# A graph network kernel: two FFN steps beside each selection step, and the update of the chosen nodes spread over three engines

**Profiler page.** The page is one execution under the profiler, slowest core; times in us unless marked ns, Lnnn a source line. Parts: engine busy times, 40 slices in busy tenths (PEclk is TensorE's granted clock), DMA queues, the critical chain, the costliest instruction groups (busy, mean ns, idle before and its releaser), DMA issues.

```text
span 3547.0 us, 51607 instructions
## 1 busy us (share of the span) xinstructions
PE 2842.3 (80%) x17241; PEld 2529.1 (71%) x17241; DVE 2175.6 (61%) x5133; ACT 1528.3 (43%) x2928; POOL 1725.2 (49%) x1691
## 2 busy tenths in 40 slices
PE   8457777677777767683668999989899899899998
PEld 7246666566666656573567978878788788788887
DVE  9433444444444445664566777877777778777654
ACT  5102222122232224252244655656656556565565
POOL 0466565656666662454554545444545445453200
PEclk9979888889898888695677999999999999999999
DMA  2645454545555452166566776766766767676544
GB/s 91 190 152 175 142 154 144 156 151 158 162 154 160 147 157 76 33 216 184 169 207 206 223 224 204 228 216 207 231 200 226 226 194 235 200 224 212 156 131 138
DMA packets 369271, 625.87 MB, mean 176 GB/s; under 512 B 86045, under 2 KB 237599, under 8 KB 368995
## 3 DMA queue, kind: packets, MB, share of 16 engines
q1 hardware_dynamic: 290659, 407.24, 35.8%
q0 software_dynamic: 75168, 211.78, 21.0%
q10 hardware_dynamic: 3168, 3.42, 0.3%
HBM read 508.86 MB, written 113.37 MB: 175 GB/s over the span
## 4 chain that ended last, share of the span: by engine, by line
PE 34%; DVE 12%; issue 5%; ACT 3%; another core or an unknown queue 2%; DMA 1%; SPq 0%; DVEq 0%; POOL 0%; ACTq 0%
PE PB L116 25%; PE PB L2142 2%; DVE G L2428 2%; PE PB L2115 2%; DVE WGl L2434 2%; PE PB L2117 2%; DVE XR L2596 1%; PE PB L2130 1%; DVE H1l L2584 1%; PE PB L2177 1%; DVE AR L2466 1%; ACT TFm L2353 1%; DVE OT L2406 0%; DVE H2l L2584 0%
## 5 line engine op out<-in xcount | busy, mean ns | idle before, releaser
L2086 POOL DMA_INDIRECT G<-tab,SRCL x784 | 856.3, 1092 | 869.1 <-DVE WGl L2434 649.9
L899 POOL DMA_INDIRECT G<-tab,SRCL x782 | 770.4, 985 | 490.9 <-issue 221.8
L2353 ACT ACTIVATE TFm<-PB,BIA,SCL 128x512 f32<-128x512 f32 (+1 forms) x416 | 312.6, 751 | 342.5 <-PE PB L116 277.3
L931 PE MATMUL PB<-G,OR 128*128 128x257 f32 x782 | 272.5, 434 | 94.6 <-DVE OR L1023 40.0
L116 PE MATMUL PB<-H1h,MW 128*128 128x512 f32 (+1 forms) x832 | 299.0, 403 | 43.4 <-DVE YTMl L2535 25.5
L2280 ACT CAST WGh<-G 128x1056 fp32r<-128x1056 f32 x196 | 210.1, 1072 | 253.5 <-DVE G L2428 142.7
L116 PE MATMUL PB<-MW,H2h 128*128 128x256 f32 x1568 | 300.8, 290 | 13.8 <-DVE H2l L2584 7.6
L116 PE MATMUL PB<-YTMh,MW 128*128 128x512 f32 (+1 forms) x832 | 293.4, 402 | 3.5 <-ACT TF L2318 3.5
L932 PE MATMUL PB<-G,OR 128*128 128x257 f32 x782 | 263.3, 421 | 0.0
L116 PEld LDWEIGHTS PB<-MW,H2h 128*128 128x128 f32 x1568 | 248.0, 193 | 20.8 <-issue 9.3
L2434 DVE TENSOR_TENSOR WGl<-G,WGh 128x1056 fp32r<-128x1056 f32 x196 | 245.6, 1253 | 19.8 <-ACT WGh L2280 11.0
(11 more groups left out here) (345 smaller groups left out, 7910.4 us busy)
## 6 DMA issues: line engine op xcount, KB each, us to landing
MW<-msplit SPq DMA_DIRECT2D x312, 512.0 KB
ord<-OR SPq DMA_DIRECT2D x392, 128.0 KB
OR<-ord SPq DMA_DIRECT2D x196, 256.0 KB
ROW<-relrow SPq DMA_DIRECT2D x196, 128.0 KB
G<-tab,SRCL POOLq DMA_INDIRECT x1566
msplit<-FWs SPq DMA_DIRECT2D x68, 256.0 KB
tab<-ACC SPq DMA_DIRECT2D x7, 896.0 KB, 7.4
resd<-RSG SPq DMA_DIRECT2D x49, 128.0 KB, 2.1
```

The costliest lines, as they stand in the source:

```text
L899: po.indirect_dma_start(b.G[:, u % RU, q, 0:256], None, c.tab0, bass.IndirectOffsetOnAxis(ap=c.SRCL[:, 2 * u + q:2 * u + q + 1].bitcast(U3 ...
L931: pe.matmul(PB[w % 2][:, 0:257], b.OR[:, u % RH, 0, :], b.G[:, u % RU, 0, :], start=first, stop=False)
L2086: po.indirect_dma_start(b.G[:, j % RP, u, :], None, c.tab1, bass.IndirectOffsetOnAxis(ap=c.SRCL[:, 4 * j + u:4 * j + u + 1].bitcast(U32), ...
L2353: a.activation(b.TM[:, m, 0:n], PB[of][:, 0:n], ACT.Relu, bias=b.BIA[:, l, q:q + 1], scale=b.SCL[:, l, q:q + 1]).then_inc(relu, 1)
```

**Timings so far.**

| | us |
|---|---|
| median of three runs (3512.05 to 3535.54) | 3525.65 |
| the profiled execution's own time | 3548.71 |
| its span in the profile | 3547.0 |
| PE busy | 2842.3 (80%) |
| DVE busy | 2175.6 (61%) |
| ACT busy | 1528.3 (43%) |
| POOL busy | 1725.2 (49%) |

**Computes.**

```python
def _L0_ffn_ref(x, attention_mask, wr, br, w1, b1, w2, b2):   # one sequence here, after norming
    weights = (jnp.einsum('bsd,do->bso', x, wr) + br)[..., 0]
    k = max(1, int(CAPACITY * s))
    kk = k - 1
    _, idx = jax.lax.top_k(weights, k)
    sel_idx = idx[:, :kk]                                     # 3124 of 6250 nodes
    sel = jnp.take_along_axis(x, sel_idx[:, :, None], axis=1)
    h = jax.nn.gelu(jnp.einsum('bkd,dh->bkh', sel, w1) + b1)
    y = jnp.einsum('bkh,hd->bkd', h, w2) + b2
    y = y * w_sel[..., None]
    processed = jnp.zeros_like(x).at[batch_idx, sel_idx].set(y)
    return processed + x
...
x = x + _L0_gnn_ref(_layernorm(x), ...)
x = x + _L0_ffn_ref(_layernorm(x)[None], ...)[0]
x = x + _L1_gnn_ref(_layernorm(x), ...)
```

**Modification.** A search step is put after every second FFN step only. The updates behind the search cover groups 0 and 1 on VectorE; for groups 2 to 4 (and in attend for 5 to 10) ScalarE multiplies ACC by WSEL and GpSimd adds to X, where GpSimd did both. The statistics in attend are grouped anew: {2..4}, {5..8}, {9..12} in place of {3..6}, {7..12}.

```diff
--- before.py
+++ after.py
@@ -65,9 +65,9 @@
 RG = 4
 RH = 4
 RL = 3
-EARLY, BESIDE, POOLED = 3, 6, 11
-STATS = {6: 3, 12: 7}
-STATS_AHEAD = {0: (3, 4), 1: (5, 6), 2: (7, 8), 3: (9,), 4: (10,), 5: (11, 12)}
+EARLY, BESIDE, POOLED = 2, 5, 11
+STATS = {4: 2, 8: 5, 12: 9}
+STATS_AHEAD = {0: (2, 3, 4), 1: (5,), 2: (6,), 3: (7, 8), 4: (9,), 5: (10,), 6: (11, 12)}
 PASSES = ((0, 0), (0, 1), (1, 0))
 
 
@@ -612,10 +612,11 @@
                 plan.extend(waiting)
             yield u
 
-    picks = []
+    picks, turn = [], [0]
 
     def pick():
-        if picks:
+        turn[0] += 1
+        if picks and turn[0] % 2:
             plan.append(picks.pop(0))
 
     def wsum(h):
@@ -681,7 +682,8 @@
                 plan.append(("rows", h))
             kinds.append(dense(g, h))
             h += (L + 1) // 2
-        picks.extend([("pick", n) for n in range(NPICK)] + [("update", g) for g in range(EARLY)] + [("update_mom",)])
+        picks.extend([("pick", n) for n in range(NPICK)] + [("update", g) for g in range(EARLY)]
+                     + [("scale", g) for g in range(EARLY, BESIDE)] + [("update_mom",)])
 
     interleave(units() if fast else [], both_kinds(graph(), kinds), QB, QM)
     while picks:
@@ -700,11 +702,15 @@
                                   op0=ALU.mult, op1=ALU.add)
 
 
-def add_tokens_pool(po, own, c, tiles):
+def scale_tokens(a, c, tiles):
 
     for k in tiles:
-        ins = po.tensor_scalar(c.ACC[:, k, :], c.ACC[:, k, :], c.WSEL[:, k:k + 1], None, ALU.mult)
-    own.done(ins)
+        ins = a.activation(c.ACC[:, k, :], c.ACC[:, k, :], ACT.Identity, scale=c.WSEL[:, k:k + 1])
+    return ins
+
+
+def add_tokens_pool(po, c, tiles):
+
     for k in tiles:
         ins = po.tensor_tensor(c.X[:, k, :], c.X[:, k, :], c.ACC[:, k, :], ALU.add)
     return ins
@@ -904,11 +910,9 @@
 
     po = nc.gpsimd
     on = Awaited(po)
-    on.wait_ge(S.selected, 1)
-    own = Own(po, S.pool)
     for g in range(EARLY, BESIDE):
-        on.wait_ge(S.taken, half_of(GROUPS[g][-1]) + 1)
-        add_tokens_pool(po, own, c, GROUPS[g])
+        on.wait_ge(S.scaled, g - EARLY + 1)
+        add_tokens_pool(po, c, GROUPS[g])
 
 
 def g_in(S, r):
@@ -1228,6 +1232,11 @@
             sl = slice(SGROUPS[g][0], SGROUPS[g][-1] + 1)
             on.wait_ge(S.var, g + 1)
             a.activation(c.TMPC[:, sl], c.TMPA[:, sl], ACT.Sqrt).then_inc(S.std, 1)
+        elif step == "scale":
+            g, = x
+            on.wait_ge(S.selected, 1)
+            on.wait_ge(S.taken, half_of(GROUPS[g][-1]) + 1)
+            scale_tokens(a, c, GROUPS[g]).then_inc(S.scaled, 1)
         elif step == "update_mom":
             twice_roots(a, on, c, S.xvar, S.xstd, 0, slice(0, GROUPS[EARLY - 1][-1] + 1))
         elif step == "turn_rows":
@@ -1257,7 +1266,7 @@
     pieces = first_pieces(A)
     S = named(nc, c, "l1", "dve consts w_in0 w_in1 w_lo g_in0 g_in1 g_in2 g_in3 g_in4 g_in5 edge_mm onehot evac shift tile_mm sums uv uv_t uv_hi uv_lo "
                            "uv_mm et emb ssq length var std rows rows_t rows_hi rows_lo wsum hid gelu ht_hi ht_lo "
-                           "out_mm taken part total hot_out0 hot_out1 hot_out2 hot_out3 shift_out piece_in piece_hi piece_lo piece_out selected pool xvar xstd")
+                           "out_mm taken part total hot_out0 hot_out1 hot_out2 hot_out3 shift_out piece_in piece_hi piece_lo piece_out selected scaled xvar xstd")
 
     G = named(nc, c, "l1g", "row onehot sum")
 
@@ -1324,6 +1333,8 @@
 def attend_plan():
     plan = [("rows", 0), ("turn_rows", 0)]
     for g, tiles in enumerate(GROUPS):
+        if BESIDE + g < POOLED:
+            plan.append(("scale", BESIDE + g))
         plan += [("stats", x) for x in STATS_AHEAD.get(g, ())]
         if g + 1 < len(GROUPS):
             plan.append(("rows", g + 1))
@@ -1379,8 +1390,6 @@
 def attend_pool(nc, c, b, S, plan):
     po = nc.gpsimd
     on = Awaited(po)
-    own = Own(po, S.pool)
-    add_tokens_pool(po, own, c, GROUPS[BESIDE]).then_inc(S.updated, 1)
     on.wait_ge(S.bias_in, 32)
     for step, *x in plan:
         if step == "rows":
@@ -1388,8 +1397,10 @@
             on.wait_ge(S.rows, g + 1)
             for k in GROUPS[g]:
                 po.tensor_tensor(c.X[:, k, :], c.X[:, k, :], b.fbe[:, :], ALU.add).then_inc(S.bias, 1)
-            if BESIDE + 1 + g < POOLED:
-                add_tokens_pool(po, own, c, GROUPS[BESIDE + 1 + g]).then_inc(S.updated, 1)
+        elif step == "scale":
+            g, = x
+            on.wait_ge(S.scaled, g - BESIDE + 1)
+            add_tokens_pool(po, c, GROUPS[g]).then_inc(S.updated, 1)
 
 
 def attend_pe(nc, c, b, S, plan):
@@ -1538,7 +1552,7 @@
 def attend(nc, c, A):
     st = ExitStack()
     b = attend_alloc(nc, lambda n, s, dt=F32: st.enter_context(nc.sbuf_tensor(n, s, dt)))
-    S = named(nc, c, "att", "dve pool affine_in bias_in zero updated we_in gw_in var std rows z_t z_out z_hi z_lo prod "
+    S = named(nc, c, "att", "dve scaled affine_in bias_in zero updated we_in gw_in var std rows z_t z_out z_hi z_lo prod "
                             "bias xd_out h_out a_out res res_out0 res_out1 res_out2 res_out3 tab1_out top top_mm em ns nd nd_exp nd_lo nd_out")
     plan = attend_plan()
     attend_sp(nc, c, b, S, A, plan)
```

**Forecast.** It took a chain through VectorE to bound the kernel during selection. The first stage came to 25 - 22 = +3 to +4 us, the next to a net +2 us, uncertain: 3530 us, range 3509 to 3546.

**Effect.** The kernel now needs 0.78% more time.

The kernel after takes 3548.31 us (median of 10 runs, 3541.52 to 3564.14), the kernel before on the same chip 3525.18 us (median of 10). The ratio is 1.0078, 95% interval 1.0055 to 1.0100: slower by about 27 us. Measured once more beside the experiments, the pair gave 1.0073 (1.0048 to 1.0098).

A forecast was written before the change was run, and what follows sets the result against it.

The forecast's parts named there:

- The sign: Whole kernel: slightly slower, with +3 to +4 us in the first stage and +2 us net in the next; within 1% 0.93.
- the one on attend: Next stage, attend: shorter GpSimd work against a third round of moments and 24 scalings on ScalarE; net +2 us, uncertain.
- mostly in idle time: Attend: ScalarE takes 24 scalings, mostly while otherwise idle; no size of its own within the net +2 us.
- the extra round: Attend: statistics closed in three rounds of moments instead of two, the first ahead of the second group's rows; one read as 1505.8 to 1510.4 us.
- the lighter GpSimd: Attend: GpSimd gets shorter because scaling leaves it; no size of its own within the net +2 us.
- the six wide gaps: Search, between digits on VectorE: each grows from 0.5 to near 3 us, 2.5 us more; 20 us together with the narrow gaps.
- the turn and the output: Search: the last row block's turn and an output, now inside the selection, add 5 us.
- the three narrow ones: Search, narrow gaps between digits: 1.6 us more for each, within the 20 us for all gaps.
- 13 us left and 22 saved: Tail after selection: one FFN end, two updates of 3.5 us, moments 4.6 us, scaling beside; about 13 us remain of 34.7.
- +3 to +4 us: First stage, search and tail together: 25 us added to the search less 22 us saved in the tail.
- The rival named: Search: TensorE's and ScalarE's work hides behind the digits, tail's 20 us saved, 3508 us; faster by over 1% was given 0.04.
- A term called uncertain: Attend: the net +2 us for shorter GpSimd work, three rounds of moments and 24 scalings on ScalarE.

**Why the prediction was wrong.**

Predicted were 3530 us and no change to speak of; it became 3548.31 us, slower by 0.78% (0.55 to 1.00%). The sign was right, the size was not, and the step that failed is the one on attend, the stage of graph attention behind the update. The main cause is that there VectorE came to wait for a scaling on ScalarE and a sum on GpSimd behind it (8.3 us), and that the moments are closed in three rounds (7.7 us). Below, the search is the finding of the threshold, digit by digit; the tail is what the first stage does after it.

**Main cause.** Attend was given +2 us, "uncertain", with ScalarE's scalings "mostly in idle time". It took 18.5 us more (149.8 us after 131.3). Two things make it up:

- A chain over three engines. For groups 8 to 10 the plan puts the scaling in the same step as the statistics that need it, so on ScalarE it stands behind the copies of the preceding products, and VectorE waited for GpSimd for 2.84, 4.50 and 4.50 us. With the scalings issued two groups earlier, all else equal, attend took 139.9 us and the waits were gone; with them given back to GpSimd, which runs a group ahead, 139.6 us. Against 148.2 us, the mean of four traces with attend as changed, that is 8.3 and 8.6 us. The prediction had summed ScalarE's load and asked whether there was idle time for it; there was. It had not asked when a scaling may start in ScalarE's order, nor seen that in the kernel before GpSimd ran a group ahead of its reader.
- The regrouping. Moments are closed in three rounds instead of two, the first ahead of the second group's rows. With the old grouping put back on top of the earlier scalings, attend went from 139.9 to 132.2 us: 7.7 us. The prediction saw the extra round but set the lighter GpSimd against it, and that gave almost nothing back. One round takes VectorE 3.1 us (1580.10 to 1583.15 us in after), with the rows of the next group behind it. TensorE waited 5.30, 5.54 and 5.81 us for them in the kernel with three rounds, 5.62 and 6.01 us in the one with two, so one round more is some 5.5 us of the 7.7. What makes the rest (the first round coming earlier, or one group more to update in attend) is open.

The prediction read one round as 4.6 us from the chain; in before's timeline it lasts from 1505.85 to 1509.71 us, 3.9 us, and the rest is the first tile normed with it. It also counted twelve blocks closed in three rounds; they are eleven groups.

**Search.** That two FFN steps beside a digit would stretch the gap between two digits from 0.5 to near 3 us, because the second one's hidden product is queued behind the digit's column sum, was right: 3.45 us in a wide gap (tiles of 256 columns). The search grew by 25.5 us where the prediction had 25. The total is closer than its parts, which is luck: the six wide gaps grew by 17.1 us together, where 20 had been put for them with the turn and the output in them, and the three narrow ones by 6.9 us, where some 5 had. That the order on TensorE is the reason is shown for 7.7 us of it: with the column sum put behind the next hidden product the search took 55.6 us instead of 63.3. The rest stays argued: TensorE's own two steps (24 matmuls, 0.21 us apart at the low clock, 5.1 us) are longer than the digit (3.1 us) and its two remainders (0.8 us).

**Tail.** Predicted 13 us left and 22 saved; measured 15.0 and 19.7. The two updates with their statistics took 7.7 us, where 7 had been put: the second sum, beside GpSimd's adding, took 3.16 us and the first 1.67 (see the last section). The moments took 4.7 us for 4.6, and the FFN work left over 2.6, where 1.4 remained for it. A further 2.2 us lie between the stages (7.2 after 5.0), which no term had; they came in every kernel with the new grouping and the doubled pace (6.7 to 7.2), and not with either undone (4.9, 4.8). Why is open.

**Sum.** The first stage was set at +3 to +4 us and is +8.0; with one selection step after each FFN step it took 78.6 us for the three parts together, against 85.5, so the doubled pace costs 6.9 us in these traces and is a loss, not a gain. It may be more: with one step each, the end of the tail ran at a granted clock of 0.50, where before had 0.92. It is the smaller part: of the 25 us that the stages explain, 17 (the mean of 148.2 less 131.3) lie in attend.

**The other side.** The rival named, 3508 us because TensorE's and ScalarE's work hides behind the digits, did not come: the gaps grew from 9.0 to 33.1 us in all, as a hidden product queued behind a column sum can't start before VectorE has counted.

**Range.** The upper end, 3546 us, lay 2 us under the time. A term called uncertain that rests on three engines handing a tile on within one step deserved a bound of the size of its full chain, not of its spare capacity: scaling 1.71 us and sum 2.77 us are 4.5 us a group, and three groups make 13.5 us.

**What to carry to other kernels.**

When an operation moves to a less busy engine, ask where in that engine's order it lands and how far ahead of its reader, before asking whether there is room: here the slower engine, running one group ahead, did as well (139.6 us) as the faster pair in good order (139.9) and 8.6 us better than the same pair in the order given (148.2). In a loop in which one engine's step must go through another's queue (a count here, a column sum there), put into the gap only work whose inputs are queued ahead of that step. Each further round into which a batch of small dependent operations (moments and roots) is split costs the engine behind it a wait, here some 5.5 us of TensorE's; it takes an engine that really waits for the first result to make up for it.

**What the runs showed of the hardware.**

Some of VectorE's operations grew longer while GpSimd worked. The update of four tiles took 1.67 us almost alone and 3.16 us beside GpSimd's sums, in the tail of after; the statistics of four tiles, which read X alone, took 1.41 us beside the sums (at 1477.03 us) and 1.41 us with GpSimd idle (at 1553.00 us, in attend). The timelines of DVE and POOL:

```profile
1470.49 1.67 DVE L701 SCALAR_TENSOR_TENSOR X<-ACC,WSEL,X 128x256 f32<-128x256 f32 x4
...
1473.84 3.16 DVE L701 SCALAR_TENSOR_TENSOR X<-ACC,WSEL,X 128x256 f32<-128x256 f32 x4
```

```profile
1471.94 9.06 POOL L715 TENSOR_TENSOR X<-X,ACC 128x256 f32<-128x256 f32 x12 [109.80 <-ACT ACC L708]
```

The Trainium skill (SBUF — State Buffer, section "SBUF: two separate sides") says of this pair that they hold a shared pair of ports exclusively, an instruction at a time, when VectorE has two SBUF inputs and GpSimd reads SBUF; the trace agrees with it, 3.16 us against 1.67.

On GpSimd the multiplication by a per-node weight (median 936 ns for 128x256 in before) cost more than the sum of two tensors (732 ns); on ScalarE the same multiplication took 500 ns, on VectorE product and sum together about 0.42 us.

With longer stalls in attend TensorE's granted clock was lower, too: 0.88 of full speed on average in before, 0.83 in after and 0.87 with the scalings ahead (between its levels of 1.2 and 2.4 GHz). For the same 686 matmuls it was busy 92.6, 97.8 and 94.7 us. What of the 18.5 us this makes was not separated.
